# Another order of the steps of a decoder layer, with relative keys, first maxima and inputs on other queues and semaphores

### What does this kernel compute?

```python
# self attention; idx = clip(k - q, -20, 20) + 20, rk2 = rel_k[idx], rv2 = rel_v[idx]
attn = softmax((einsum('bhqd,bhkd->bhqk', q, k) + einsum('bhqd,qkd->bhqk', q, rk2)) / scale)
x = einsum('bhqk,bhkd->bhqd', attn, v) + einsum('bhqk,qkd->bhqd', attn, rv2)
x = layernorm(x_in + x @ Wo.T + bo)
# cross attention: the same without relative terms, causal, keys and values from ctx
x = layernorm(x + cross_attention(x, ctx))
# experts
h1 = gelu(einsum('td,edh->teh', flat, rw1) + rb1)
mixed = einsum('ted,te->td', einsum('teh,ehd->ted', h1, rw2) + rb2, top2_weights)
x = layernorm(x + shared(flat) + mixed)
```

### Which lines change?

The order of the steps is another. The relative keys' six copies are issued by GpSimd instead of SyncE. The first of three rows of maxima per m and cm step is issued by ScalarE, as soon as it is written; SyncE issues the other two. The input loads have a semaphore for each of the two buffers. On TensorE and ScalarE the first xT stands ahead of the weights. The loads of relative values and experts are steps of the list (lrv, lex).

Of the order, the first lines (to 0p2) and the last lines, before (-) and after (+):

```diff
-0load 1load 0xT 0q 0v 0k 0cT 0loadc 0st_q 0st_k 1xT 0ck 1q 0bias.0 0cv 0bias.1 0bias.2 0bias.3 0bias.4 0bias.5
-0bias.6 0bias.7 0p1.0 0p1.1 0p1.2 0p1.3 0p1.4 0p1.5 0m.0 0p1.6 0p1.7 0p2.0 0m.1 0p2.1 0p2.2 0p2.3 0pv.0 0p2.4
...
-3c1.0 3c1.1 2up.14 3c1.2 3c1.3 2up.15 3c1.4 3cm.0 2up.16 3c1.5 3c1.6 2dn.6 2up.17 3c2.0 3c1.7 2dn.7 3c2.1 3cm.1
-3c2.2 3c2.3 3cpv.0 2dn.8 3c2.4 3c2.5 3cpv.1 3c2.6 3c2.7 3cpv.2 3cpvT.0 2fln 3cX 3cpvT.1 3cpv.3 3cpvT.2 3cpvT.3
-3cXT 3co 3cln 3x2T 3r 3up.0 3up.1 3up.2 3up.3 3g 3up.4 3dn.0 3up.5 3dn.1 3dn.2 3up.6 3up.7 3up.8 3up.9 3up.10
-3dn.3 3up.11 3dn.4 3up.12 3up.13 3dn.5 3dn.6 3up.14 3up.15 3up.16 3up.17 3dn.7 3dn.8 3fln
+0load 0xT 1load 0q 0st_q 0v 0k 0loadc 1xT 1q 0bias.0 0bias.1 0bias.2 0st_k 0bias.3 0lrv 0bias.4 0bias.5 0bias.6
+0lex 0bias.7 0p1.0 0p1.1 0cT 0p1.2 0p1.3 0p1.4 0p1.5 0m.0 0p1.6 0p1.7 0p2.0 0m.1 0p2.1 0p2.2 1st_q 0p2.3 0cv
...
+2up.4 2up.5 2up.6 2dn.2 2up.7 2up.8 3st_cq 2dn.3 2up.9 3c1.0 3c1.1 3c1.2 3c1.3 3c1.4 2up.10 3cm.0 3c1.5 3c1.6
+2up.11 3c1.7 3c2.0 2dn.4 3c2.1 3cm.1 2dn.5 3c2.2 3c2.3 3cpv.0 3c2.4 3c2.5 3cpvT.0 3cpv.1 3c2.6 3c2.7 3cpv.2 3cX
+3cpvT.1 2up.12 3cpvT.2 3cpv.3 2up.13 3cpvT.3 2up.14 2up.15 3cXT 2up.16 3co 2dn.6 3cln 2up.17 2dn.7 3x2T 3r 3up.0
+3up.1 3up.2 2dn.8 3up.3 3g 3up.4 3up.5 2fln 3dn.0 3dn.1 3up.6 3dn.2 3up.7 3up.8 3up.9 3up.10 3dn.3 3up.11 3up.12
+3up.13 3dn.4 3dn.5 3up.14 3dn.6 3up.15 3up.16 3up.17 3dn.7 3dn.8 3fln
```

The rest of the code, where SyncE (sp), GpSimd (g), TensorE (pe) and ScalarE (act) are touched:

```diff
-        ld_x = sem("ld_x")
+        ld_x = [sem(f"ld_x{i}") for i in range(2)]
...
             load_c(0)
-
-            sp.wait_ge(rel_step, 5)
-            sp.wait_ge(rk_zero, 1)
-            for c in range(NC):
-                sp.dma_start(RK[stack_rows(c, 1), :], relp[:, K_PART[c], :]).then_inc(ld_rk, 16)
...
                 sp.wait_ge(mp_step[a], 4 * (2 * ch + t) + 4)
-                for p in range(NSH):
+                for p in range(1, NSH):
...
             g.wait_ge(c_pool, 9)
+            g.wait_ge(rk_zero, 1)
+            g.wait_ge(rel_step, 5)
+            for c in range(NC):
+                nc.gpsimd.dma_start(RK[stack_rows(c, 1), :], relp[:, K_PART[c], :]).then_inc(ld_rk, 16)
             zeros(1)
...
-            weights(0)
-            pe.wait_ge(ld_b, 16 * 4)
-            nc.tensor.transpose(ps_f[3][:, 0:NQ], brows, ident[0:NQ, 0:NQ]).then_inc(wt_ps, 1)
...
                 if what == "xT":
-                    pe.wait_ge(ld_x, 16 * NB * (ch + 1))
+                    pe.wait_ge(ld_x[ch % 2], 16 * NB * (ch // 2 + 1))
                     transposes(s, lambda b: xin[ch % 2][:, b, :])
+                    if s == FIRST:
+                        weights(0)
+                        pe.wait_ge(ld_b, 16 * 4)
+                        nc.tensor.transpose(ps_f[3][:, 0:NQ], brows, ident[0:NQ, 0:NQ]).then_inc(wt_ps, 1)
...
+                elif what in ("m", "cm"):
+
+                    a = int(what == "cm")
+                    act.wait_ge(mp_step[a], 4 * (2 * ch + t) + 1)
+                    dst = QS[a][KZ:KZ + 1, t * P * QD:(t + 1) * P * QD]
+                    nc.scalar.dma_start(dst.rearrange("o (r i) -> o r i", i=QD), MP[a][:, 0, t, :]).then_inc(shifted[a][t], 16)
```

More of the change, by code:

```diff
@@ L74 @@
 SCHEDULE = """
-0load 1load 0xT 0q 0v 0k 0cT 0loadc 0st_q 0st_k 1xT 0ck 1q 0bias.0 0cv 0bias.1 0bias.2 0bias.3 0bias.4 0bias.5
-0bias.6 0bias.7 0p1.0 0p1.1 0p1.2 0p1.3 0p1.4 0p1.5 0m.0 0p1.6 0p1.7 0p2.0 0m.1 0p2.1 0p2.2 0p2.3 0pv.0 0p2.4
-0p2.5 0pv.1 0p2.6 0p2.7 0pvT.0 0pvT.1 0pv.2 1st_q 1k 0w2.0 0w2.1 0w2.2 0pv.3 0w2.3 0pvT.2 0pvT.3 0w2T.0 0w2T.1
-0w2T.2 0w2T.3 1bias.0 1loadc 1bias.1 0X 0XT 1bias.2 1bias.3 0o 1bias.4 1bias.5 1v 0ln 0st_ck 1st_k 1bias.6
-1bias.7 1p1.0 0x1T 0cq 1p1.1 1p1.2 0st_cq 1cT 1p1.3 1p1.4 2load 1m.0 0c1.0 0c1.1 0c1.2 0c1.3 1p2.0 1p2.1 0c1.4
@@ L80 @@
[L80 to L94, removed]
@@ L95 @@
-3p2.3 3cv 2cXT 3p2.4 3pv.0 3p2.5 3p2.6 3pv.1 3p2.7 2co 1dn.8 3pvT.0 3pv.2 3w2.0 3pvT.1 3w2.1 2x2T 2cln 3pv.3
-3w2.2 1fln 2r 3w2.3 3pvT.2 3pvT.3 3w2T.0 3w2T.1 3w2T.2 2up.0 3w2T.3 3X 2up.1 2up.2 2g 3XT 2up.3 3o 3ln 2up.4
-2dn.0 2up.5 2dn.1 3x1T 2up.6 3cq 2up.7 2up.8 2dn.2 2dn.3 2up.9 2up.10 3st_cq 2up.11 2dn.4 2up.12 2dn.5 2up.13
-3c1.0 3c1.1 2up.14 3c1.2 3c1.3 2up.15 3c1.4 3cm.0 2up.16 3c1.5 3c1.6 2dn.6 2up.17 3c2.0 3c1.7 2dn.7 3c2.1 3cm.1
-3c2.2 3c2.3 3cpv.0 2dn.8 3c2.4 3c2.5 3cpv.1 3c2.6 3c2.7 3cpv.2 3cpvT.0 2fln 3cX 3cpvT.1 3cpv.3 3cpvT.2 3cpvT.3
@@ L100 @@
-3cXT 3co 3cln 3x2T 3r 3up.0 3up.1 3up.2 3up.3 3g 3up.4 3dn.0 3up.5 3dn.1 3dn.2 3up.6 3up.7 3up.8 3up.9 3up.10
-3dn.3 3up.11 3dn.4 3up.12 3up.13 3dn.5 3dn.6 3up.14 3up.15 3up.16 3up.17 3dn.7 3dn.8 3fln
+0load 0xT 1load 0q 0st_q 0v 0k 0loadc 1xT 1q 0bias.0 0bias.1 0bias.2 0st_k 0bias.3 0lrv 0bias.4 0bias.5 0bias.6
+0lex 0bias.7 0p1.0 0p1.1 0cT 0p1.2 0p1.3 0p1.4 0p1.5 0m.0 0p1.6 0p1.7 0p2.0 0m.1 0p2.1 0p2.2 1st_q 0p2.3 0cv
+0pv.0 0p2.4 0p2.5 0pv.1 0p2.6 0pvT.0 0p2.7 0ck 0pv.2 0w2.0 0w2.1 1k 0w2.2 0w2.3 0pv.3 0pvT.1 1st_k 0pvT.2 0w2T.0
@@ new lines @@
+0pvT.3 0w2T.1 0w2T.2 0w2T.3 1bias.0 0st_ck 0X 1bias.1 1v 1loadc 0XT 1bias.2 1bias.3 0o 0ln 1bias.4 1bias.5
+1bias.6 2load 1p1.0 1bias.7 0x1T 0cq 1p1.1 1p1.2 1p1.3 1p1.4 0c1.0 0st_cq 1cT 0c1.1 0c1.2 0c1.3 0c1.4 0cm.0
+0c1.5 0c1.6 0c1.7 1p1.5 0c2.0 0c2.1 1m.0 0c2.2 0cm.1 2xT 1p1.6 0cpv.0 0c2.3 1p2.0 2loadc 1p1.7 0c2.4 0cpv.1
+0c2.5 1p2.1 0cpvT.0 0c2.6 1m.1 0c2.7 0cpv.2 1pv.0 1p2.2 0cpvT.1 1p2.3 0cpvT.2 1p2.4 0cpv.3 1p2.5 1pvT.0 1p2.6
+1pv.1 0cpvT.3 1p2.7 1cv 0cX 2q 2st_q 1pvT.1 1pv.2 1pv.3 2k 1w2.0 2v 0cXT 1ck 1pvT.2 1w2.1 0co 1w2.2 1w2.3
@@ new lines @@
+2bias.0 1pvT.3 1st_ck 2bias.1 0cln 1w2T.0 1w2T.1 2bias.2 1w2T.2 1w2T.3 0x2T 2bias.3 1X 2bias.4 0r 2st_k 1XT
+0up.0 0up.1 2bias.5 1o 0up.2 0g 2bias.6 2bias.7 0up.3 1ln 2p1.0 2p1.1 1x1T 0dn.0 1cq 0up.4 2p1.2 2p1.3 0up.5
+0up.6 0dn.1 0up.7 2p1.4 0dn.2 0up.8 0up.9 1c1.0 1st_cq 2m.0 1c1.1 0dn.3 0up.10 1c1.2 1c1.3 0up.11 1c1.4 1cm.0
+3load 0up.12 1c1.5 0up.13 2p2.0 0dn.4 1c1.6 2p1.5 0dn.5 1c2.0 1c2.1 0up.14 3xT 2p2.1 2p2.2 0dn.6 2p1.6 0up.15
+1c1.7 0up.16 2p1.7 0up.17 1c2.2 1cm.1 2pv.0 2p2.3 2m.1 0dn.7 1cpv.0 1c2.3 3q 3k 2pvT.0 1c2.4 2pv.1 1c2.5 0dn.8
@@ new lines @@
+1cpv.1 2p2.4 1cpvT.0 2pvT.1 3st_q 3loadc 2p2.5 2cT 2p2.6 1cpv.2 2p2.7 2pv.2 0fln 1c2.6 1cpvT.1 1cX 1c2.7 1cpvT.2
+2w2.0 2pv.3 2w2.1 2pvT.2 1cpv.3 2w2.2 1cpvT.3 2ck 3v 1cXT 3bias.0 2w2.3 1co 2pvT.3 3bias.1 3bias.2 2w2T.0 3st_k
+2w2T.1 1cln 3bias.3 2cv 3bias.4 2w2T.2 2w2T.3 2X 1x2T 3bias.5 3bias.6 1r 2XT 1up.0 2st_ck 1up.1 2o 3bias.7 1up.2
+1g 3p1.0 2ln 1up.3 1dn.0 3p1.1 2x1T 1up.4 2cq 3p1.2 1up.5 3cT 3p1.3 1up.6 1dn.1 1up.7 1up.8 3p1.4 1up.9 1dn.2
+2c1.0 2st_cq 2c1.1 3ck 2c1.2 1up.10 2c1.3 1dn.3 2c1.4 1up.11 2cm.0 1up.12 2c1.5 2c1.6 1dn.4 1up.13 2c2.0 2c1.7
@@ new lines @@
+1dn.5 2c2.1 2c2.2 2cm.1 1up.14 3p1.5 1up.15 2c2.3 3m.0 2cpv.0 3p1.6 1dn.6 2c2.4 2c2.5 2cpv.1 3p2.0 2cpvT.0 3p1.7
+3st_ck 2c2.6 2cpv.2 2c2.7 2cpvT.1 1up.16 3m.1 1up.17 3p2.1 2cpv.3 3p2.2 3p2.3 1dn.7 3p2.4 2cpvT.2 2cpvT.3 3p2.5
+3p2.6 2cX 1dn.8 3pv.0 2cXT 3p2.7 3pvT.0 2co 3pv.1 3w2.0 3w2.1 3pv.2 3pvT.1 2x2T 3w2.2 2cln 1fln 2r 3pv.3 3w2.3
+3pvT.2 3pvT.3 3w2T.0 3w2T.1 3w2T.2 3w2T.3 3X 3cv 2g 3XT 2up.0 3o 3ln 2up.1 2up.2 2dn.0 3x1T 2up.3 3cq 2dn.1
+2up.4 2up.5 2up.6 2dn.2 2up.7 2up.8 3st_cq 2dn.3 2up.9 3c1.0 3c1.1 3c1.2 3c1.3 3c1.4 2up.10 3cm.0 3c1.5 3c1.6
@@ L126, in build @@
     ORDER = steps(SCHEDULE)
+    FIRST = (0, "xT", 0)
     WEIGHTS_AT = next(s for s in ORDER if s[1] in ("ck", "cv", "bias"))
@@ L337, in load_x @@
                 for b in range(NB):
-                    sp.dma_start(xin[ch % 2][b * QD:(b + 1) * QD, :, :], xv[ch, b]).then_inc(ld_x, 16)
+                    sp.dma_start(xin[ch % 2][b * QD:(b + 1) * QD, :, :], xv[ch, b]).then_inc(ld_x[ch % 2], 16)
             def load_c(ch):
@@ L424, in _ @@
                     stack(ch, what[3:])
-                    if ch == 0 and what == "st_k":
-                        load_relative_values()
-                        load_experts()
+                elif what == "lrv":
+                    load_relative_values()
+                elif what == "lex":
+                    load_experts()
                 elif what in ("m", "cm"):
@@ L740, in weights @@
                 nc.scalar.copy(wT[:, 4 * a + 2:4 * a + 4, :], src[:, 2:4, :]).then_inc(wt_sb, 1)
[L742 to L745, removed]
             for s in ORDER:
@@ L760, in _ @@
                                        ps[:, :].rearrange("p (a b j) -> p b a j", a=NQ, b=NB)).then_inc(T_ready[what], 1)
+                        if s == FIRST:
+                            weights(0)
+                            act.wait_ge(wt_ps, 5)
+                            nc.scalar.copy(bcol[:, :], ps_f[3][:, 0:NQ]).then_inc(wt_sb, 1)
+                            act.wait_ge(wt_sb, 3)
                     else:
                         nc.scalar.copy(dst[:, :], ps[:, :]).then_inc(T_ready[what], 1)
+                elif what in ("m", "cm"):
[3 more added lines that the diff above has]
+                    nc.scalar.dma_start(dst.rearrange("o (r i) -> o r i", i=QD), MP[a][:, 0, t, :]).then_inc(shifted[a][t], 16)
                 elif what in SLOT:
```

### Where does the old version spend its time?

The page is one execution under the profiler, slowest core; times in us unless marked ns, Lnnn a source line. Parts: engine busy times, 40 slices in busy tenths (PEclk is TensorE's granted clock), DMA queues, the critical chain, the costliest instruction groups (busy, mean ns, idle before and its releaser), DMA issues.

```text
span 462.7 us, 11287 instructions
## 1 busy us (share of the span) xinstructions
PE 389.7 (84%) x4718; PEld 288.0 (62%) x4729; DVE 301.6 (65%) x630; ACT 231.8 (50%) x329; POOL 76.3 (16%) x84
## 2 busy tenths in 40 slices
PE   3775477847899999999999899998999998639992
PEld 2444147734566967777788585876777767526772
DVE  4339972699966787887776778788964475333233
ACT  2380074712578672478775822587853426513340
POOL 9700000201240120004411200123111003510001
PEclk9796579968999999999999999999999999968998
DMA  4559027040014603010122430011110300000000
GB/s 106 167 118 274 3 57 193 21 125 4 6 38 127 174 24 102 4 51 13 38 77 75 116 103 1 4 38 23 52 26 1 104 1 6 1 23 1 1 1 23
DMA packets 29325, 26.87 MB, mean 58 GB/s; under 512 B 12578, under 2 KB 27867, under 8 KB 28507
## 3 DMA queue, kind: packets, MB, share of 16 engines
q1 hardware_dynamic: 28442, 26.02, 20.6%
q10 hardware_dynamic: 832, 0.13, 0.2%
HBM read 18.38 MB, written 7.35 MB: 56 GB/s over the span
## 4 chain that ended last, share of the span: by engine, by line
PE 58%; DVE 19%; DMA 7%; ACT 6%; issue 5%; SPq 4%; POOL 1%; POOLq 0%; DVEq 0%; ACTq 0%
PE ps_f L719 13%; PE ps_f L708 12%; PE ps_s L545 8%; PE ps_f L571 6%; DVE ST L930 4%; PE ps_f L671 3%; DVE MX L933 3%; PE ps_f L579 3%; DMA QS<-MP 3%; ACT ST L786 2%; DVE MX L937 2%; PE ps_f L524 2%; PE ps_f L518 2%; PE ps_s L554 2%; DVE ST L961 2%
## 5 line engine op out<-in xcount | busy, mean ns | idle before, releaser
L545 PE MATMUL ps_s<-QS,KS 125*128 125x128 bf16 (+1 forms) x768 | 79.4, 246 | 15.2 <-DVE ST L930 9.8
L545 PEld LDWEIGHTS ps_s<-QS,KS 125*128 125x128 bf16 (+1 forms) x768 | 63.2, 104 | 42.0 <-issue 14.5
L833 ACT ACTIVATE HT<-ps_f,hb 128x512 f32<-128x512 f32 x72 | 48.7, 687 | 80.5 <-PE ps_f L708 38.2
L719 PEld LDWEIGHTS ps_f<-w,HT 128*128 128x128 f32 x576 | 69.2, 192 | 10.0 <-issue 7.4
L719 PE MATMUL ps_f<-w,HT 128*128 128x128 f32 x576 | 73.3, 279 | 0.0
L708 PE MATMUL ps_f<-x2T,w 128*128 128x512 f32 x144 | 72.5, 612 | 0.0
L483 POOL TENSOR_SCALAR_AFFINE_SELECT PC<-PC 128x1024 f32<-128x1024 f32 x32 | 34.7, 1092 | 144.8 <-ACT PC L797 144.7
L790 ACT ACTIVATE ST<-ST 128x1024 f32<-128x1024 f32 x32 | 33.5, 1058 | 48.3 <-DVE ST L961 47.9
L1045 DVE SCALAR_TENSOR_TENSOR acc<-ps_f,gw,acc 128x128 f32<-128x128 f32 x128 | 35.8, 342 | 33.1 <-PE ps_f L719 32.9
L930 DVE TENSOR_TENSOR ST<-ps_s,ST 128x1024 f32<-128x1024 f32 x32 | 38.6, 1207 | 13.8 <-PE ps_s L545 13.8
L937 DVE TRANSPOSE_TENSOR_REDUCE MX<-ps_s 128x32 f32<-128x1024 f32 x32 | 38.8, 1235 | 6.3 <-PE ps_s L545 6.2
(11 more groups left out here) (114 smaller groups left out, 527.5 us busy)
## 6 DMA issues: line engine op xcount, KB each, us to landing
parts_by_head<-part SPq DMA_DIRECT2D x16, 384.0 KB, 2.6
QS<-parts_by_head SPq DMA_DIRECT2D x24, 256.0 KB, 3.7
KS<-parts_by_head SPq DMA_DIRECT2D x24, 256.0 KB, 4.9
xin<-in_x SPq DMA_DIRECT2D x16, 64.0 KB, 2.1
cin<-in_ctx SPq DMA_DIRECT2D x4, 256.0 KB, 4.5
w<-in_L_ffn_rw SPq DMA_DIRECT2D x1, 1024.0 KB
out_x<-acc SPq DMA_DIRECT2D x16, 64.0 KB, 1.7
QS<-MP SPq DMA_DIRECT2D x48, 8.0 KB, 2.1
```

Source lines behind the costliest of these rows:

```text
L545: last = nc.tensor.matmul(ps[:, o:o + S], KS[a][0:kd, c:c + S], queries(a, kd, h, j), start=not masked and j == 0, stop=j == NB - 1, skip_ ...
L719: last = nc.tensor.matmul(ps[:, b * E:(b + 1) * E], HT[n % 2][:, f, b * S:(b + 1) * S], w2[:, e, f, :], start=f == 0, stop=f == NF - 1 and ...
L833: nc.scalar.activation(HT[n % 2][:, f, :], ps[:, :], ACT.Gelu, bias=hb[:, e, f:f + 1]).then_inc(ht_ready, 1)
```

### How fast was the old version?

| | |
|---|---|
| time, median of 3 runs | 468.42 us (467.56 to 469.28) |
| the profiled execution: its own time, span | 464.9 us, 462.7 us |
| mean granted TensorE clock | 0.936 |
| busy: TensorE matmul, weight load | 389.7 us (84%), 288.0 us (62%) |
| busy: VectorE, ScalarE, GpSimd | 301.6 us (65%), 231.8 us (50%), 76.3 us (16%) |

### What happened to the run time?

The kernel now needs 2.9% less time.

The changed kernel took 452.87 us (median of 4 runs, 452.07 to 456.56), the kernel before 468.85 us (4 runs). The medians are 16.0 us apart. The ratio of the runs is 0.971, with a 95% interval of 0.9673 to 0.9747, which stands for 13 to 14 us of 468; in 23 later runs the kernel before took 467.02 us, 14.2 us more than the changed one. So the gain is 14 to 16 us. The profiled executions have spans of 450.7 and 462.7 us, 12.0 us apart; that of before (464.9 us) is among its fastest, so the traces show less than the medians do.

A forecast was written before the change was run, and what follows sets the result against it. TensorE was taken to set the pace between 80 and 400 us, with gains only where it idles. From 468.4 us, 4 for the start and 8 for the end gave 456.4, rounded up to 457.5 us, range 450 to 465.

The forecast's parts named there:

- The end: 400 to 430 us: held-back up and dn steps of chunk 2 fill TensorE's idle time, 7 us, plus 1 us for the clock.
- they take about 10 us wherever they stand: Chunk 2's six up and three dn steps kept for the end: what they fill of 9.1 us idle time is gained.
- The clock: 400 to 430 us: TensorE's granted clock, 0.77 before, gets higher, counted as 1 us.
- The start: First bias matmul, at 25.38 us before, comes about 4 us earlier, and the VectorE chain behind it passes that on.
- run 4 us earlier: Not a run's label: at the start, the forecast that the first bias matmuls come about 4 us before 25.38.
- The middle: 80 to 200 us, where TensorE idles 15.2 us: the order changes, direction unknown, counted as zero.
- The rival: 80 to 200 us: idle time of 15.2 us doubles, ScalarE's waits holding PSUM tiles; 471.6 us; slower by over 0.3%: 0.07.

### Why the gain came, and where the prediction was wrong

**The main cause** is the new order of the steps, not the queues or semaphores alone: the new code with the old order took 467.82 us, the kernel before beside it 467.02. A good half of the gain is made in the last 170 us, mostly by one thing: chunk 3's chain is let ahead of chunk 2's expert steps, and these fill the waits of that chain. Its cross queries take about 12 us from projection to landing, and its residual sum and layer norm leave TensorE 4.6 us with nothing. TensorE's idle time from 400 to 430 us fell from 9.14 to 0.75 us. Old code and old order up to the end of chunk 3's self attention, and the new order from there, gave 460.86 us, 7.0 us less; starting the new order at chunk 2's cross scores (281 us), 459.62, 8.3 us less. With only the last part of the order new, from chunk 3's cross scores on, it was 2.7 us. The other 6 to 8 us come only with the changed kernel's first 280 us, and their cause stays open.

**The direction, range and size.** 457.5 us was forecast in a range of 450 to 465; 452.87 was measured. The forecast gain of 11 us was 3 to 5 us short of the measured 14 to 16.

**The end, forecast as 8 us.** The prediction counted 7 us of idle time filled by three dn and six up steps of chunk 2, held back for the end, and 1 us for a higher clock. In the two traces, the stretch from chunk 3's cross query projection to the end took 104.4 us before and 99.0 after, although it holds 4.4 us more work: a gain of 9.8 us. TensorE idles 13.9 us in it instead of 20.9, so 7.0 us of the 9.8 are filled idle time. The size held, but the reason given did not: "they take about 10 us wherever they stand" overlooks what the steps did where they stood. They covered the landing of chunk 3's cross queries. With only the end of the order changed, TensorE stood 5.1 us at that place and the kernel gained 2.7 us. The change gains more since it also holds back three up and one dn step (3 x 0.86 + 1.78 = 4.4 us) from the place ahead of the query projection, so that 10.5 us instead of 6.2 us of work cover the landing; the wait there is 0.3 us. The gains don't add: the same end of the order is worth 2.7 us in the old order and 11.5 us in the new one, where the old end put back took 464.32 us. That both moves came together in this change is luck for the forecast, which had thought of one.

**The clock, forecast as 1 us.** In the kernel before, TensorE waited 1.4, 1.7 and 0.7 us between 400 and 408 us and then 4.6 us for the layer norm; the output projection between the last two, and what ran up to 420 us, had the granted clock 0.50, its lower level. After, with these waits filled, it stays at 1.00. From chunk 3's transposes ahead of the experts to the end it took 48.4 us before and 47.2 after, although a dn step of 1.78 us was added there: 3.0 us came back, three times the forecast, and the idle time of that stretch was 9.2 us in both. The output projection, ahead of that stretch, took 2.09 us before and 0.97 after. The Trainium skill (TensorE: Matmul & The Clock Gate, "What's actually happening") says that the gate passes either half or all of the pulses and nothing between. The trace agrees as far as it shows: 0.50 in the 5 us stretches of the hole, 1.00 in the filled ones, and the same steps longer by factors of 1.8 to 2.2; values between are means of stretches in which the clock changed.

**The start, forecast as 4 us.** SyncE was to send the parts of q earlier, and the first bias matmuls were to run 4 us earlier and pass this on. This step failed. The parts of q did leave 2.05 us earlier (14.70 against 16.75) and the relative keys were no obstacle, but the first bias matmuls ran at 25.60 instead of 25.38. The new order puts the copies of the second weights behind ScalarE's work on chunk 1's query projection, which waits until q's stacking has landed (22.78), and the bias step waits for all weights. One wait on an in-order engine was traded for another. With those weights put ahead of the projection the bias matmuls ran at 22.98, but the time was 453.19 us: of 2.6 us, 1.25 reached the first scores and 0.25 chunk 2's cross scores. So the assumption behind the step, that a lead at the start passes through, is not borne out either; one trace each does not refute it.

**The middle, forecast as 0.** What the start did not give was made up somewhere before 280 us, and that is luck. The changed kernel reaches chunk 2's cross scores at 280.7 us. The kernel with the old code and the old order up to there, and the same TensorE steps done by then, reaches them at 284.9, 4.2 us later (one trace each). Three kernels with the new beginning lie between 280.4 and 280.7 us, three with the old order between 283.7 and 284.2, although they have done 2.2 us less work by then. The profile of the kernel before that the prediction read is the exception, with 280.6, so the two main traces hide a part of the gain. In which steps it arises was not tried, nor whether the new code has a part in it together with the new order; TensorE's idle time up to there does not tell (47.7 to 50.8 us with the new beginning, 49.6 to 53.1 with the old). From there on the changed kernel takes 170.0 us, and the old code with the same order from there 172.7; the ratios 0.971 [0.967, 0.975] and 0.981 [0.974, 0.988] just touch.

**The rival** that the idle time between 80 and 200 us would double did not come about: it was 15.2 us in both. ScalarE's waits for the maxima, in the old order, cost nothing measurable.

### What carries over to other kernels?

Work that fills a hole may have been filling another one where it stood: before counting a hole as gain, look at what the filler covered where it stood, a transfer's landing above all. Let the last piece's chain run ahead of independent work of the piece before it, as early as its data allows, and leave enough of that work for every wait of the chain. Don't count a lead won at the start of a long kernel until a later stage is shown to keep it; here 2.6 us at the first bias matmuls were 1.25 us one stage later.

The Trainium skill (Perfetto Trace Analysis, "Optimization Strategy") advises to find the gaps on the most contended engine and then what blocks it. The runs here bear that out and add a step: after the move, the same question has to be put to the place that was emptied.

### What did the runs show of the hardware?

GpSimd issued the six copies of the relative keys in 3.30 us (518 ns each, median), SyncE, in the kernel before, in 4.18 (625 ns); from GpSimd's queue they landed after a median of 2.0 us. Of the rows of maxima in the changed kernel, ScalarE issued one in 477 ns, SyncE in 581 (medians). The Trainium skill (DMA: Bandwidth & Descriptors, "Issuing engine by pattern") calls the hardware queues of SyncE and ScalarE generally faster than GpSimd's; for the issue of these small copies alone the traces show the reverse.

The same order and code up to chunk 2's cross scores took 280.6 us in one profile of the kernel before, and 283.7 and 284.0 us in those of its two variants that differ only behind that point. A difference of 3 us between two single traces of this kernel is thus no evidence; the medians are.
